# Whole adj rows around adjT's second halves, three turned blocks, an earlier second load of x, a later load of W and a shared tail

## The diff under test

The adj rows are loaded whole (8 KB a row, five buffers, thirteen blocks, three are turned). Four of them are issued ahead of adjT's second halves, nine behind. The order of the symmetric sums follows. x's second load goes into freed buffers ahead of W and of the end of the first product; W is loaded behind it and split after `low_y(4)`. The corrections come earlier in the third product, the load of the edge count by VectorE and ScalarE earlier too, and ScalarE normalises three of the four half blocks. `low_w` itself is not changed: its first step waits for all eight high parts.

```diff
...
 GW = GB * P
-TURNED = 4
+TURNED = 3
 SPLIT = 2
...
 E0 = 1.0 - DIAG
-WARM_UP = 26
+WARM_UP = 32
 assert EP * EC == E and (1 << LOG_N) == N and HEADS * DK == D
...
         x_again = place(0, [P, NB, D], f32)
+        x_group = [place(at * K, [P, 4, D], f32) for at in (168, 176, 152, 144)]
         sym8 = place(32 * K, [P, NB, N], f8)
...
         own = place(128 * K, [P, NB, 2, OWN], f16)
-        w_in = place(160 * K, [P, 2, KB, D], f32)
+        w_in = place(0, [P, 2, KB, D], f32)
         wT = place(144 * K, [P, 2, KB, 2, D], f16)
         stage = [place((160 if n < 4 else 96) * K + 4 * K * n, [P, GW], f32) for n in range(8)]
-        rows_in = [place(at * K, [P, N // 2], f32) for at in (128, 132, 136, 140, 144, 148, 152, 156, 176, 180)]
+        rows_in = [place(at * K, [P, N], f32) for at in (128, 136, 144, 152, 176)]
         yT = place(160 * K, [P, NB, 2, OWN], f16)
...
         key_query = place(176 * K, [P, 2, D], f32)
-        squares = place(176 * K, [P, 2, D], f32)
+        squares = place(184 * K + 4 * K, [P, 2, D], f32)
         bias = place(180 * K, [P, 2, D], f32)
...
         LOADED = list(range(TURNED, NB))
-        LOADS = [(b, 0) for b in LOADED] + [(b, 1) for b in LOADED]
         TURNS = [(b, h) for b in range(TURNED) for h in range(2)]
-        EARLY = 4
-        SYM_ORDER = LOADS[0:EARLY]
-        for t in range(8):
-            SYM_ORDER = SYM_ORDER + [LOADS[EARLY + t], TURNS[t]]
-        SYM_ORDER = SYM_ORDER + LOADS[EARLY + 8:]
+        EARLY, LAST = 4, 2
+        SYM_ORDER = [(b, 0) for b in LOADED[:EARLY]] + TURNS + [(b, 1) for b in LOADED[:EARLY]]
+        SYM_ORDER = SYM_ORDER + [(b, h) for b in LOADED[EARLY:] for h in range(2)]
         KEPT_BY_DVE, HIGH_BY_DVE = 8, 2
...
             def load_adj(n):
-                b, half = LOADS[n]
-                if n >= 10:
-                    sp.wait_ge(*added(*LOADS[n - 10]))
-                elif n >= 8:
+                if n >= 5:
+                    sp.wait_ge(*added(LOADED[n - 5], 1))
+                elif n == 4:
                     sp.wait_ge(s_xlo, NB)
-                sp.dma_start(rows_in[n % 10], adj_rows[b, :, half * HALF:(half + 1) * HALF]).then_inc(s_rows_in[n % 10], 16)
+                sp.dma_start(rows_in[n % 5], adj_rows[LOADED[n]]).then_inc(s_rows_in[n % 5], 16)
 
...
                 load_adj(n)
-            for j in range(4):
+            for j in range(NB):
                 load_adjT(1, j)
-            for i in range(12):
-                load_adjT(1, 4 + i)
-                if i < 8:
-                    load_adj(EARLY + i)
-            for n in range(EARLY + 8, 2 * len(LOADED)):
+            for n in range(EARLY, len(LOADED)):
                 load_adj(n)
-            sp.wait_ge(s_cast, cast_count(1, NB - 1))
-            for k, w in enumerate((wkT, wqT)):
-                sp.dma_start(w_in[:, k], w.rearrange("(k p) d -> p k d", p=P)).then_inc(s_w, 16)
-            sp.wait_ge(s_sym, 2 * NB)
-            for k, b in enumerate((bk, bq)):
-                sp.dma_start(bias[:, k], b.partition_broadcast(P)).then_inc(s_bias, 16)
 
+            sp.wait_ge(s_cast, cast_count(1, NB - 1))
+            for g in range(4):
+                if g == 1:
+                    sp.wait_ge(*added(LOADED[9], 1))
+                elif g == 3:
+                    sp.wait_ge(s_sym, 2 * NB)
+                sp.dma_start(x_group[g], x.rearrange("(b p) d -> p b d", p=P)[:, 4 * g:4 * g + 4]).then_inc(s_again[g], 16)
             sp.wait_ge(s_mm1, NB)
...
             sp.wait_ge(s_ownlo, NB // 4)
-            for q in range(4):
-                sp.dma_start(x_again[:, 4 * q:4 * q + 4], x.rearrange("(b p) d -> p b d", p=P)[:, 4 * q:4 * q + 4]).then_inc(s_again[q], 16)
+            for k, w in enumerate((wkT, wqT)):
+                sp.dma_start(w_in[:, k], w.rearrange("(k p) d -> p k d", p=P)).then_inc(s_w, 16)
+            sp.wait_ge(s_sum, 8)
+            for k, b in enumerate((bk, bq)):
+                sp.dma_start(bias[:, k], b.partition_broadcast(P)).then_inc(s_bias, 16)
             for b in range(NB):
...
                 sp.dma_start(acc_rows[b], acc[:, b]).then_inc(s_accst, 16)
-            for b in range(OB):
-                for h in range(2):
-                    cols = slice(h * D // 2, (h + 1) * D // 2)
-                    sp.wait_ge(s_norm3, 2 * b + h + 1)
-                    sp.dma_start(out_rows[b][:, cols], res3[:, b, cols]).then_inc(s_out, 16)
+            sp.wait_ge(s_norm3_act, 1)
+            sp.dma_start(out_rows[0][:, 0:D // 2], res3[:, 0, 0:D // 2]).then_inc(s_out, 16)
+            sp.wait_ge(s_norm3_act, 2)
+            sp.dma_start(out_rows[0][:, D // 2:D], res3[:, 0, D // 2:D]).then_inc(s_out, 16)
+            sp.wait_ge(s_norm3, 1)
+            sp.dma_start(out_rows[1][:, D // 2:D], res3[:, 1, D // 2:D]).then_inc(s_out, 16)
             sp.wait_ge(s_out, 2 * 16 * OB)
...
                     nc.tensor.matmul(ps[:, n, :], adjT8[:, 0, n * P:(n + 1) * P], xhl[:, 0, part], start=part == 0, stop=False)
-            for j in range(1, NB - QUARTER):
+            for j in range(1, NB - LAST):
                 for n in range(GB):
...
                 pe.wait_ge(s_xlo, NB)
-                dense(n, NB - QUARTER, NB)
-            for j in range(NB - QUARTER):
+                dense(n, NB - LAST, NB)
+            for j in range(NB - LAST):
                 pe.wait_ge(s_cast, cast_count(1, j))
...
             for n in range(GB, GB + 4):
-                dense(n, NB - QUARTER, NB)
+                dense(n, NB - LAST, NB)
             for n in range(GB + 4, NB):
...
             pe.wait_ge(s_ylo, NB - 3)
-            product(0, range(0, 8), parts[0][1], 0)
+            product(0, range(0, 4), parts[0][1], 0)
             row_sums()
             select_y(14, NB)
-            product(0, range(8, 14), parts[0][1], 0)
-            product(0, range(14, NB), parts[0][1], 0)
-            product(1, range(NB), parts[1][1], 1)
+            product(0, range(4, 12), parts[0][1], 0)
             corrections()
+            product(0, range(12, NB), parts[0][1], 0)
+            product(1, range(NB), parts[1][1], 1)
             product(1, range(0, 12), parts[2][1], 2)
...
             A.activation(early[:, 1:2], ones16[:, 0:1], ACT.Sqrt)
-            for n in range(8, 14):
+            for n in range(8, 15):
                 keep(n)
...
                 A.activation(own[:, b, 0], adjT8[:, b, 0:OWN], ACT.Copy, scale=dhi32[:, b:b + 1]).then_inc(s_ownhi, 1)
-            for n in range(14, NB):
-                keep(n)
-            act.wait_ge(s_w, 32)
-            for w in range(2):
-                for k in range(KB):
-                    A.activation(wT[:, w, k, 0], w_in[:, w, k], ACT.Copy, scale=WS).then_inc(s_whi, 1)
+            keep(NB - 1)
+
+            def high_w():
+                act.wait_ge(s_w, 32)
+                act.wait_ge(s_sum, NB)
+                for w in range(2):
+                    for k in range(KB):
+                        A.activation(wT[:, w, k, 0], w_in[:, w, k], ACT.Copy, scale=WS).then_inc(s_whi, 1)
 
...
                 act.wait_ge(s_y, k + 1)
-                if k == 0:
-                    act.wait_ge(s_wlo, 2 * KB)
                 A.activation(yT[:, k, 0], ps[:, y_bank(k), 0:OWN], ACT.Copy, scale=yscale[:, k:k + 1]).then_inc(s_yhi, 1)
...
                 deviations(g)
-                if g == 1:
+                if g == 2:
                     high_y(0)
                     high_y(1)
-                elif g == 2:
+                elif g == 3:
                     high_y(2)
                     high_y(3)
-                    for b in range(4):
-                        high_v(b)
-            A.activation(early[:, 0:1], ones16[:, 0:1], ACT.Exp)
             high_y(4)
-            for k in range(5, 11):
-                high_v(2 * k - 6)
-                high_v(2 * k - 5)
+            high_w()
+            high_y(5)
+            for k in range(6, 13):
+                high_v(2 * k - 12)
+                high_v(2 * k - 11)
                 high_y(k)
-            high_y(11)
-            high_y(12)
+            A.activation(early[:, 0:1], ones16[:, 0:1], ACT.Exp)
+            act.wait_ge(s_count, 1)
+            edges_found = act.value_load(count[0:1, 0:1], min_val=0, max_val=E + OVER * EP)
             high_edges()
-            for k in range(13, NB):
+            high_v(14)
+            high_y(13)
+            high_v(15)
+            for k in range(14, NB):
                 high_y(k)
...
 
-            act.wait_ge(s_count, 1)
-            edges_found = act.value_load(count[0:1, 0:1], min_val=0, max_val=E + OVER * EP)
             with act.If(edges_found > SLOTS):
                 general_path()
+            def normalise(m, h):
+                cols = slice(h * D // 2, (h + 1) * D // 2)
+                A.activation(res3[:, m, cols], ps[:, OUT_BANKS[m * (h + 1)], cols], ACT.Identity,
+                             scale=inverse3[:, m, 1:2], bias=inverse3[:, m, 2:3]).then_inc(s_norm3_act, 1)
+
```

(165 more changed lines are left out.)

## The computation

```python
x  = layernorm(x + attention_factor(x, adj, pairs, Wq, bq, Wk, bk) @ x)   # 2048 x 512
# scores (q.k)/8 only at the pairs that are edges, 1e-7 on the diagonal, softmax over the edges of adj
S  = (adj + adj.T) * 0.5 + I                       # adj: 2048 x 2048, about 0.4% ones, all ones on the diagonal
d  = S.sum(1) ** -0.5
x  = layernorm(x + adj @ (d[:, None] * S * d[None, :]) @ x)
```

## Baseline

| | |
|---|---|
| time, median of 3 runs | 256.89 us (254.78 to 258.13) |
| the profiled execution: its time | 254.79 us |
| its span, slowest core (core 5) | 253.0 us (other cores from 245.1 us) |
| TensorE busy | 222.0 us (88%), granted clock 0.947 on this core |
| VectorE, ScalarE, GpSimd busy | 140.8, 99.7, 108.6 us |
| moved by DMA | 46.41 MB; some 300 GB/s from 20 to 120 us |

### One profiled run, no edit

How to read it: one execution, slowest core, us unless ns; L and a number is a source line. 1 busy time by engine, 2 the same in 40 slices (tenths; PEclk the granted TensorE clock), 3 DMA queues, 4 the chain that set the end, 5 groups by cost and what they waited for, 6 DMA issues and landing times.

```text
span 253.0 us, 3700 instructions; the slowest of 8 cores (245.1 to 253.0 us)
## 1 busy us (share of the span) xinstructions
PE 222.0 (88%) x1363; PEld 132.6 (52%) x1363; DVE 140.8 (56%) x371; ACT 99.7 (39%) x199; POOL 108.6 (43%) x101
## 2 busy tenths in 40 slices
PE   7799999999975579299999999991999999999960
PEld 5244444444542244044443689881789858546830
DVE  0523223466633466886914659793868955335445
ACT  3356576605413132820004942999841300300000
POOL 5688888888507788878885400000004000000000
PEclk9799999999997979979999999998699999999977
DMA  6999999999999999999530199970001300000002
GB/s 146 237 328 312 280 320 278 329 291 325 286 292 293 281 312 290 306 315 287 159 106 3 11 265 371 406 280 2 0 4 41 87 0 0 3 0 0 3 8 86
DMA packets 20091, 46.41 MB, mean 183 GB/s; under 512 B 4389, under 2 KB 5026, under 8 KB 20066
## 3 DMA queue, kind: packets, MB, share of 16 engines
q1 hardware_dynamic: 16992, 45.10, 56.1%
q0 software_dynamic: 2800, 0.92, 3.6%
q10 hardware_dynamic: 274, 0.08, 0.2%
HBM read 41.28 MB, written 4.72 MB: 182 GB/s over the span
## 4 chain that ended last, share of the span: by engine, by line
POOL 40%; issue 34%; PE 15%; DVE 5%; DMA 4%; POOLq 0%; ACT 0%; ACTq 0%; DVEq 0%
POOL arena L368 40%; PE ps L606 6%; PE ps L532 3%; PE ps L475 2%; DMA arena<-shift 2%; PE ps L511 1%; DMA arena<-x,arena 1%; PE ps L482 1%; DVE arena L1268 1%; DVE arena L1261 1%; PE ps L465 0%; DVE arena L1038 0%; DVE arena L1028 0%; DVE arena L1027 0%; DVE arena L1029 0%
## 5 line engine op out<-in xcount | busy, mean ns | idle before, releaser
L421 PE MATMUL ps<-arena 128*128 128x512 f16 x496 | 112.8, 388 | 5.3 <-ACT arena L701 4.8
L368 POOL DMA_INDIRECT arena<-adj,arena x80 | 102.1, 1276 | 35.3 <-issue 32.4
L421 PEld LDWEIGHTS ps<-arena 128*128 128x128 fp8e4 x496 | 49.0, 100 | 65.5 <-issue 6.9
L532 PE MATMUL ps<-arena 128*128 128x256 f16 x512 | 59.7, 279 | 5.3 <-DVE arena L1126 5.3
L532 PEld LDWEIGHTS ps<-arena 128*128 128x128 fp8e4 x512 | 51.0, 100 | 12.8 <-DVE arena L1126 5.6
L701 ACT ACTIVATE arena<-arena 128x1024 fp8e4<-128x1024 f32 x30 | 31.7, 1057 | 51.0 <-DMA arena<-adjT 41.6
L1055 DVE SCALAR_TENSOR_TENSOR arena<-arena 128x1024 fp8e4<-128x1024 f32 x24 | 29.5, 1231 | 21.4 <-DMA arena<-adj 16.8
L863 DVE SCALAR_TENSOR_TENSOR arena<-arena 128x512 f16<-128x512 f32 x16 | 11.1, 695 | 28.3 <-ACT arena L710 16.6
L373 POOL DMA_INDIRECT arena<-x,arena x2 | 2.2, 1090 | 50.8 <-DVE arena L927 50.5
L606 PE MATMUL ps<-arena 128*128 128x256 f16 (+1 forms) x144 | 22.8, 320 | 0.0
L606 PEld LDWEIGHTS ps<-arena 128*128 128x128 f16 x144 | 14.6, 102 | 7.8 <-issue 0.2
(11 more groups left out here) (205 smaller groups left out, 151.1 us busy)
## 6 DMA issues: line engine op xcount, KB each, us to landing
arena<-adjT SPq DMA_DIRECT2D x30, 512.0 KB
arena<-adj SPq DMA_DIRECT2D x24, 512.0 KB
arena<-x SPq DMA_DIRECT2D x16, 256.0 KB
arena<-x SPq DMA_DIRECT2D x4, 1024.0 KB, 11.1
acc_tab<-arena SPq DMA_DIRECT2D x16, 256.0 KB, 4.8
arena<-adj,arena POOLq DMA_INDIRECT x80
arena<-adjT SPq DMA_DIRECT2D x4, 256.0 KB, 4.6
arena<-wkT SPq DMA_DIRECT2D x1, 1024.0 KB
```

The lines of the kernel that those rows point to most:

```text
L368: pool.indirect_dma_start(valid[:, c:c + 1], None, adj_flat, bass.IndirectOffsetOnAxis(ap=idx[:, c:c + 1], axis=0)).then_inc(s_valid, 16)
L421: r = nc.tensor.matmul(ps[:, n % 4 if n >= 8 else n, :], adjT8[:, j, n * P:(n + 1) * P], xhl[:, j, part], start=(j == part == 0), stop=(j ...
L532: r = nc.tensor.matmul(ps[:, y_bank(k), 0:OWN], sym8[:, j, k * P:(k + 1) * P], own[:, j, part], start=(j == part == 0), stop=(j == NB - 1 ...
```

## Forecast, written ahead of the run

Until about 143 us TensorE does the first product while loads run at some 300 GB/s; later stages are nearly pure TensorE work. Terms -12 +1.5 +3 -5, about -12.5 us, gave 244 us, range 237 to 251.

## Measured

Run time went down by 7.7%.

The changed kernel takes 236.72 us (235.58 to 237.70, four runs) against 256.45 us (254.78 to 258.13, four runs, one more than in the table above) of the kernel before: ratio 0.9229, 95% interval 0.9152 to 0.9306, 19.7 us less. The profiled execution's slowest core (core 7) has a span of 235.3 us; its time is 237.18 us.

A forecast was written before the change was run, and what follows sets the result against it.

The forecast's parts named there:

- the waits in the turns and for adjT go: First product: TensorE's waits of 8.5 us in the turns and 4.81 us for adjT's last halves should both go.
- the second product starts at about 131 us, 12 us less: After the last adj row's sums and the inverse roots, the second product starts at about 131 instead of 143.1 us.
- an idle TensorE gives back 1 or 2 us at a lower clock: Ahead of the second product: of the 12 us gained, idle TensorE loses 1 or 2 us (1.5 in the sum).
- the wait of 5.31 us ahead of block 8 goes: Second product: TensorE's wait for the y scales falls from 5.31 to about 1 us, since x comes early.
- the W split makes a new wait of 6 to 8 us ahead of block 9: Second product: W, moved behind x, is split between low_y(4) and low_y(5), making a new TensorE wait of 6 to 8 us.
- the stage loses about 3 us: Second product's stage: the shorter y-scale wait and the new W wait together cost about 3 us.
- the tail gives about 5 us: Kernel's end: early corrections, early load of the edge count and ScalarE sharing the normalising save about 5 us.
- 10.4 us of work between low_y(4) and low_y(5): W split: eight highs of 617 ns on ScalarE, then eight lows of 684 ns on VectorE, together 10.4 us.
- The way to the other side: First product: TensorE outruns adjT's later second halves, last adj rows slip, W wait adds: 257 us; slower given 0.04.

The follow-up runs named there:

- the nearest run: Changed kernel with whole adj rows put back between adjT's second halves and the turns' sums back behind sums of those rows; 236.84 us, ratio 0.9312.

## Looking back

### Why the prediction was wrong, step by step

The forecast was 244 us, a gain of 12.5 us; measured were 236.72 us, a gain of 19.7. The direction was right, the size was outside the range.

**The main cause of the measured gain.** It is that the first layer's rows on VectorE and ScalarE no longer start from the end of the first product. In the kernel before two things hung on that end, the W split and x's second load. The rows began right behind the W split, 9.9 to 10.1 us behind the start of the second product on every core, and TensorE then stood 5.1 to 5.3 us ahead of its block 8. x had been issued only then, too, and was there 2 to 3.5 us before the split was over (core 5). Now both are out of the way, and the rows follow the last sum with an adj row by 10.1 us.

Taking the early x alone out of the changed kernel cost 6.3 us of the cores' mean span (7.4 of the time): VectorE then waits 4.9 to 7.5 us for x. It is the largest single part of the 16 us. The early x, the late W and the new order of ScalarE's and VectorE's work, put together on the kernel before, took 6.3 us off the mean span (4.3 off the time). The early x without the late W was not run; by the rows of the kernel before it should give next to nothing there, as the split would still hold the rows (an estimate).

The tail gave 2.4 to 4.4 us. The order of loads and sums gave 3.6 with x late and at most about 1 with x early. Those three make 12.3 to 14.3 of 16.2 us (6.3 + 2.4 or 4.4 + 3.6). What is left, 2 to 4 us, lies between the 8 KB rows (with rows loaded in halves of 4 KB again the mean span grew by 2.3 us against the nearest run), the late W, the fourth block that is no longer turned and the order within ScalarE. Of the last the traces show the size: from the first layer's first row to low_y(4) it was 23.0 us before and is 19.4 to 19.5 now, on all cores, since four steps of `high_v` and the load of an activation table on ScalarE moved behind it. I haven't separated what each gives.

**Step: the waits in the turns and for adjT go, and the second product starts at about 131 us, 12 us less.** It started at 129.42, 13.7 us less on the slowest cores and 10.4 in the mean. The mechanism was right: no wait in the turns on the slowest core (at most 0.5 us on the others), and when only the sums of the turns were placed together, with adj rows back between adjT's halves, the turn waits went, too. Missed here was a new wait: with four whole rows ahead of them, adjT's second halves come later, and on all eight cores TensorE stood 1.4 to 6.9 us for the first. It cost nothing: on five cores the row sums were the later of the two, and on all of them the first layer's rows start from the row sums. What I gave this step was wrong, though. With the loads put back between adjT's halves and the turns back among the sums TensorE had 8.6 us of waits again and began the second product at 133.7 us, and the time was 236.84 us. An earlier start of the second product is worth next to nothing where another chain sets its end. I read TensorE's waits in the first stage as the cost, and they were one only as long as x's load or the W split hung on the end of that stage: with x late the same edit cost 3.6 us.

**Step: an idle TensorE gives back 1 or 2 us at a lower clock.** The wait ahead of the second product was 1.78 us, and TensorE's granted clock from 120 to 161 us was 1.00, the full 2.4 GHz. Nothing was given back there. The clock fell behind later waits: behind the 2.38 us ahead of block 9 it was 0.64 for 3.4 us, and behind the 2.47 us for the gathered rows of x 0.72 for 6 us.

**Step: the wait of 5.31 us ahead of block 8 goes as x comes early, the W split makes a new wait of 6 to 8 us ahead of block 9, and the stage loses about 3 us.** This is the step that failed. The old wait went, though I had given it to x alone, and the W split had held the rows longer than x. The new wait came where it was forecast, but it was 2.38 us, not 6 to 8. The forecast set 10.4 us of work between low_y(4) and low_y(5) against 3.6 us of block 8. Both terms were off. The 10.4 us add up the mean lengths of single instructions, 617 and 684 ns, which overlap; the groups took 4.3 and 4.9 us, and low_y(5) was done 8.6 us behind low_y(4). I had also taken low_y(4) to be ready just when TensorE comes for it. It was ready at 154.95, 6.3 us before TensorE had finished block 8 at 161.25 (163.63 less 2.38). So 2.3 of the 8.6 us remained (2.2 to 2.4 us on five of the eight cores; on the other three no wait over 0.8 us is listed there).

From the start of the second product to its end the slowest cores lost 1.45 us (73.55 to 75.0) and the cores in the mean gained 1.3 (73.0 to 71.7), where a loss of 3 was forecast. With x, W and ScalarE's order moved on the kernel before there was no wait, as TensorE came later still, and the stage took 66.0 to 66.3 us. Beside that, the 75.0 us of the changed kernel's slowest core are the 2.38 us, 0.73 us for the edge path, 2.47 us for the gathered rows of x, which no term of the forecast had, and some 3 us that the matmuls behind the two longer waits took more at the lower clock (an estimate: 7.08 instead of 5.4 us for 48 of them, 4.31 instead of 2.78 for 24). A page of the Trainium skill, "PSUM — Partial Sum Buffer", section "Engine vs sequencer instructions", says that the queues of ScalarE and VectorE are strict FIFO; the trace agrees, since low_y(5), at 163.09, follows low_w in the program's order. The queue was respected; the time at which it reached low_w was not worked out. It follows from the start of the first layer's rows (135.03 us) and from ScalarE's 16 squares, one every 0.80 us from 138.09 on, not from TensorE.

**Step: the tail gives about 5 us.** It gave 5.5 on the slowest cores (36.35 to 30.88 us behind the second product), 4.3 in the mean. Putting the old tail back brought back the 2.1 us wait ahead of the changed rows and cost 2.4 to 4.4 us.

**The sum.** On the spans of the two slowest cores, 17.7 = 13.7 - 1.45 + 5.5. The forecast was 10.5 - 3 + 5. So 3.2 us were missed at the start of the second product, 1.55 in the stage behind it and 0.5 in the tail. But these are two different cores, 5 and 7. In the mean of the cores it is 16.1 = 10.4 + 1.3 + 4.3 (rounded): the size of the start came as forecast (in part by luck, as it had a loss of clock that did not come and lacked a wait that did), the tail was smaller by 0.7, and the whole miss, 4.3 us, lies in the stage with the W split. The 3.2 us at the start are chance of the slowest core as far as the traces show. The last 2.0 us are between the spans of two profiled executions and the medians (19.7), for the profiled execution of the kernel before was its fastest.

**The way to the other side.** It named the later adjT halves, and that wait came (2.45 us on the slowest core). It didn't reach the end, for the row sums and not TensorE set the start of what follows.

### What to carry to other kernels

Before pricing waits on the busiest engine, look for what else starts from the event that they delay, and compare the same two marks on all cores: a distance that is constant over the cores (here 9.9 us from the second product's start to the first layer's rows, later 10.1 us from the last row sum) points at the chain that sets the pace. Take everything that hangs on the end of a stage off that end (here the W split and, close behind it, the load of x), if a freed buffer allows it, before repairing the stage itself; the repairs can then be worth little. And when work is moved ahead of a gate, find out when its engine gets there, for the wait it makes is its length less the lead over that gate (here 8.6 less 6.3 us).

### What was not expected of the hardware

The time of the slowest core and the mean of the cores tell different stories: in two comparisons the gain was 19.7 and 15 us by the slowest core, and 16.1 (one pair of traces) and 16.2 us by the mean. The runs show no steady slow core: in the changed kernel's two profiles core 7 and core 0 came last. Most of what moves a core is when its adj rows have landed: the last sum began between 120.1 and 126.5 us in one execution, and the end of that core's second product followed it by 76.4 to 77.2 us on seven cores. The slowest, core 7, had 79.5 us, with a last sum at 124.9, 1.6 us before the latest.
